# Opening projections ordered by token half, and sixteen identity transposes while the inputs load

## The diff under test

TensorE's loop over the two halves moves outside the loop over the contraction steps, so the first half's nine output products are complete before the second half begins; the waits for the low parts stand in the first half alone. Ahead of the loops TensorE transposes the identity sixteen times, into banks `pj0` and `pj1`, which the first product of each then overwrites. It waits for `const_ok` 5, the count after GpSimd has written the identity.

```diff
             @block.tensor
             def _(pe):
-                for k in range(DK):
-                    pe.wait_ge(low, k + 2)
-                    for n in range(2):
-                        half = slice(n * BANK, (n + 1) * BANK)
+                pe.wait_ge(const_ok, 5)
+                for i in range(16):
+                    pe.transpose(pj[i % 2][:, 0:P], keep.ident[:], keep.ident[:])
+                for n in range(2):
+                    half = slice(n * BANK, (n + 1) * BANK)
+                    for k in range(DK):
+                        if n == 0:
+                            pe.wait_ge(low, k + 2)
                         for t, (c, m) in enumerate(tiles):
                             h, l = wd_h[:, k, c:c + m], wd_l[:, k, c:c + m]
                             last = three(pe, pj[3 * n + t][0:m, :], [(h, xT_h[:, k, half]), (h, xT_l[:, k, half]), (l, xT_h[:, k, half])],
```

## The computation

```python
c_q = hidden_states @ w_q_down              # (1024, 512) @ (512, 192)
c_kv = hidden_states @ w_kv_down            # (512, 64)
k_rope = (hidden_states @ w_k_rope)[:, None]  # (512, 64)
...
k_rope = _apply_rope(k_rope, inv_freq, mscale)
...
scores = jnp.einsum('bhsr,btr->bhst', q_lat, c_kv) + jnp.einsum('bhsd,btd->bhst', q_rope, k_rope[:, 0])
...
x = _layernorm(x + _L0_attn_ref(x, ...), axis=-1)
```

## The kernel as it stood

| | |
|---|---|
| median of the runs | 1512.86 us |
| the profiled execution's own time | 1512.49 us |
| its span | 1510.7 us |
| PE busy | 1422.4 us, 94% |
| DVE busy | 939.8 us, 62% |
| ACT busy | 813.4 us, 54% |
| POOL busy | 533.9 us, 35% |
| mean granted TensorE clock | 0.977 |

### Its profile

How to read it: one execution, slowest core, us unless ns; L and a number is a source line. 1 busy time by engine, 2 the same in 40 slices (tenths; PEclk the granted TensorE clock), 3 DMA queues, 4 the chain that set the end, 5 groups by cost and what they waited for, 6 DMA issues and landing times. The chain is left out here.

```text
span 1510.7 us, 23933 instructions
## 1 busy us (share of the span) xinstructions
PE 1422.4 (94%) x8048; PEld 1011.7 (67%) x8048; DVE 939.8 (62%) x1521; ACT 813.4 (54%) x1731; POOL 533.9 (35%) x495
## 2 busy tenths in 40 slices
PE   5699999999999999999977987999999999999997
PEld 4566776776677777677646874555555558888885
DVE  4455665555566555566668646766666427767967
ACT  3566766666666566666533322565565665333433
POOL 0134454333445443344042134404131024444442
PEclk9799999999999999999989998999999999999998
DMA  5233334333333433332410045534335032000000
GB/s 186 71 47 47 41 50 53 36 48 44 45 41 51 53 35 48 42 40 38 87 56 1 1 56 71 71 44 62 53 53 107 34 118 120 1 0 1 3 25 28
DMA packets 61666, 75.90 MB, mean 50 GB/s; under 512 B 20641, under 2 KB 42145, under 8 KB 60705
## 3 DMA queue, kind: packets, MB, share of 16 engines
q1 hardware_dynamic: 57248, 64.55, 24.6%
q0 software_dynamic: 4352, 10.49, 5.1%
HBM read 42.49 MB, written 2.10 MB: 30 GB/s over the span
## 5 line engine op out<-in xcount | busy, mean ns | idle before, releaser
L1682 DVE TENSOR_REDUCE pm<-l_sm 128x2 f32<-128x1024 f32 (+1 forms) x192 | 178.5, 956 | 96.0 <-PE l_sm L1556 59.9
L1642 ACT ACTIVATE l_probs<-l_banks 128x512 f32<-128x512 f32 (+3 forms) x366 | 165.6, 495 | 134.1 <-PE l_banks L1586 83.0
L666 ACT ACTIVATE probs<-sc,nmax 128x128 f32<-128x128 f32 (+7 forms) x256 | 190.1, 743 | 72.1 <-DVE nmax L750 68.1
L750 DVE TENSOR_REDUCE nmax<-sc 128x1 f32<-128x128 f32 (+7 forms) x256 | 193.5, 756 | 32.6 <-PE sc L493 27.1
L674 ACT COPY pt<-tb 128x512 f32<-128x512 f32 (+3 forms) x256 | 129.3, 505 | 151.1 <-PE tb L507 150.1
L507 PE MATMUL tb<-ident,probs 128*128 128x128 f32 x1152 | 172.5, 275 | 2.1 <-ACT pt L674 1.1
L78 PE MATMUL sc<-k_h,q_h 128*128 128x512 f32 (+4 forms) x384 | 144.4, 376 | 10.5 <-DVE q_l L774 8.7
L507 PEld LDWEIGHTS tb<-ident,probs 128*128 128x128 f32 x1152 | 132.1, 141 | 13.5 <-DVE pt L758 3.8
L1583 PE MATMUL l_banks<-qk_bufs 128*128 128x512 f32 (+3 forms) x366 | 134.8, 410 | 0.8 <-ACT l_probs L1642 0.4
L529 PE MATMUL mb<-pt,ckv 128*64 128x512 f32 (+2 forms) x736 | 131.7, 493 | 3.2 <-DVE x_tok L740 2.9
L78 PE MATMUL sc<-k_h,q_l 128*128 128x512 f32 (+4 forms) x384 | 132.4, 345 | 0.0
(11 more groups left out here) (288 smaller groups left out, 3107.7 us busy)
## 6 DMA issues: line engine op xcount, KB each, us to landing
gated_late<-in_gated SPq DMA_DIRECT2D x11, 768.0 KB, 13.2
wout<-in_w_out SPq DMA_DIRECT2D x16, 512.0 KB, 4.4
late<-late SPq DMA_DIRECT2D x128, 64.0 KB, 2.0
rb<-rT SPq DMA_DIRECT2D x248, 32.0 KB, 4.5
qk_bufs<-late SPq DMA_DIRECT2D x96, 64.0 KB, 5.7
qk_bufs<-late POOLq DMA_DIRECT2D x96, 64.0 KB, 6.7
nope_t<-in_nope_by_dim SPq DMA_DIRECT2D x16, 192.0 KB, 3.9
late<-in_gated SPq DMA_DIRECT2D x3, 768.0 KB, 7.9
```

Of the source, the lines that this page charges most:

```text
L666: act.activation(prob_row(n, s), score_row(n)[0], ACT.Exp, bias=nmax[:, s:s + 1], accum_out=ssum[:, n:n + 1]).then_inc(exped, 1)
L750: dve.tensor_reduce(nmax[:, n % 4:n % 4 + 1], row, axes, ALU.max, negate=True).then_inc(negmax, 1)
L1642: act.activation(probs[(NC * g + c) % RING][:, h, 0:w], e_slot(g, n)[:, 0:w], ACT.Exp).then_inc(exped, 1)
L1682: dve.tensor_reduce(pm[g % 2][:, :, s, i, half], slot(("m", g, n))[:, :, 0:w], AX.X, ALU.max, negate=True).then_inc(freed, 1)
```

## On the chip

About level: a run takes 0.23% less time than it did.

The change makes the kernel 3.35 us faster: 1509.01 us, the median of 20 runs (1504.34 to 1510.87), against 1512.36 us before (20 runs, 1510.41 to 1513.32). The ratio is 0.9977 with a 95% interval of 0.997 to 0.9984. The profiled executions, 1508.52 and 1512.49 us, differ by 3.97 us.

What follows compares the result with a forecast made beforehand. VectorE's two turns over the token halves were taken to bound the opening. Loop order, 3.6 us, and the opening at 2.4 GHz, 2.0 us, ended the second turn 5.6 us earlier, giving 1507.3 us, range 1504.5 to 1510.0.

Steps and rivals of the forecast that it cites:

- What bounds the opening: VectorE's two 5.6 us turns over the token halves end the stage, 24.33 to 35.60 us; the first half's tile comes late.
- The sum: Loop order alone: VectorE's first turn starts at 18.1 us, its second runs 26.4 to 32.0, worth 3.6 us.
- That the second turn would then wait for TensorE: VectorE's first turn is over at 23.8 us; its second waits for its own tile, unchanged in order, until 26.4.
- That the identity turns would keep the opening at 2.4 GHz: Opening matmuls, 8.66 to 13.47 us: 11 steps at 2.4 GHz instead of 1.2, 2.3 us less, 2.0 counted.
- the length of the identity turns: Ahead of the matmuls: sixteen turns of about 0.3 us at 1.2 GHz, about 2.0 to 6.8 us, gap under 2 us.
- without a wait for the low parts: Opening matmuls: low parts come 1.3 us apart, faster than nine matmuls at 2.07 us use them, so no new wait.
- That the gain reaches the end: After VectorE's second turn stages depend only on one another; 5.6 us should reach the end, clock rises shifting a microsecond or so.
- identity turns that don't hold the clock: Opening: if the turns don't raise the clock, the whole kernel takes 1509.3 us.
- the likeliest case: Whole kernel: second turn ends at about 30.0 us, 5.6 us earlier, and the kernel takes 1507.3 us.
- the term of the clock: Opening matmuls: the gain from running at 2.4 GHz behind the identity turns, 2.0 us counted.
- faster by over 0.2%: Whole kernel: this outcome had chance 0.85, against 0.12 for within 0.2% and 0.03 for slower.
- The rival, a lower clock in the first attention rounds: First attention rounds: shorter opening leaves TensorE at 1.2 GHz longer, giving back the gain and more, 1516 us; slower 0.03.

## Looking back

### Why the prediction was mostly right, and where it was not

**What bounds the opening: right.** The prediction read VectorE, not TensorE, as the engine that ends the stage: two turns of 5.6 us, one over each token half (the rotary part and the low parts), back to back from 24.33 to 35.60 us, while the second half's first products were complete at about 26.3. The main cause of the gain is that the last contraction step of the first half no longer stands behind 54 matmuls but behind 27, so VectorE's first turn fits into time in which it had been idle. (The first half has three output tiles and 36 matmuls in all, not nine products as the description of the change has it.) With the loop order changed and no identity turns VectorE's turns started at 18.01 and 26.22 us, where 18.1 and 26.4 were forecast, the next stage at 32.16 instead of 35.92, and the kernel took 1507.69 us against 1512.13, ratio 0.9971 (0.996 to 0.9982). The full change beside it took 1507.68. The sum had 3.6 us for the order and the trace shows 3.76.

**That the second turn would then wait for TensorE: right.** VectorE stands idle for 2.60 us before its second turn. That idleness is why 6.6 us of earlier start became 4.1 us of earlier end: the bound moved from VectorE's work to TensorE's completion of the second half's first output tile, whose place in the order the change leaves alone.

**That the identity turns would keep the opening at 2.4 GHz, worth 2.0 us: wrong.** Put alone ahead of the old loops the sixteen transposes of the identity changed nothing that can be measured (1512.42 against 1512.13 us, ratio 1.0001, 0.9992 to 1.001), and the next stage started 0.5 us earlier. In the two profiles of the full change it started 0.3 and 0.6 us earlier than with the order alone. That they raise the clock was right: in one profile of the full change the last of them lasted 273 ns against 421, and in the other, where all sixteen lasted at least 421, the first matmuls behind them started 0.23 us apart. What failed is that the clock would stay up until the matmuls were under way, and the step behind it is the length of the identity turns. I took one from a group's busy time over its count, 0.15 us at mostly 2.4 GHz, doubled it, and had sixteen of them reach to 6.8 us with a gap under 2 us. They took 3.67 us, 0.21 from one start to the next. The division overstates, since a group's busy time holds the whole duration of its last transpose: six of them in a row at 2.4 GHz were busy for 0.87 us, 0.15 each by the division, but 0.12 from start to start with 0.27 for the last. The identity turns ended at 5.65 us and left a gap of 3.17 us, a length for which the prediction had no row: it had allowed under 2 us and compared it with 6.7.

With eleven more identity turns placed behind the waits for the weights' high and low parts, so that no gap was over 0.65 us, the matmuls ran 0.23 us apart from the first, without a wait for the low parts, as forecast, and in the profile the next stage started at 30.23 us, 1.93 earlier than with the order alone. So 2.0 us was the right size at the next stage for a clock that stays up; the sixteen identity turns did not keep it up. That kernel's median, 1507.42 us, is only 0.27 under that of the order alone, with intervals that overlap (0.9956 to 0.9978 and 0.996 to 0.9982 of the time before), so that the 2 us reach the end isn't shown. Which gap between 0.65 and 3.17 us the clock would have outlasted wasn't tried.

In the Trainium skill, TensorE: Matmul & The Clock Gate, section "Part 1: The HAM clock gate (the "warmup" mystery)", half rate is the default, which activity releases and idleness brings back, and the number of slow matmuls of one kernel differs from run to run. The traces agree: two executions of the full change, with the same instructions, had their slow matmuls from 9.6 to 13.0 us in one and from 8.8 to 11.8 us in the other.

**That the gain reaches the end: right in kind, blurred in size.** In the first profile of the change 4.08 us at the next stage became 4.0 us at the end. In the profile of the order alone the first attention score starts 3.75 us earlier than before (52.13 to 55.88), the last transposed probabilities of the latent attention, the first layer's, start 3.3 us earlier (750.1 to 753.4), and the span is 7.4 us shorter (1503.3 to 1510.7); the extra 3.5 us are there by the first scores of the second attention (893.0 to 899.8). Nothing of the change acts between 750 and 893 us, and TensorE's mean granted clock is 0.92 in that stretch in both. What moves it there from one execution to the next was not isolated. Single times of either kernel spread over up to 6.5 us (1504.34 to 1510.87 after, 1507.86 to 1514.38 before, beside the other kernels), and the intervals of the two ratios, 0.997 to 0.9984 and 0.9963 to 0.9981, overlap, so a gain of 3.35 us in one set and of 4.45 us in the other don't contradict each other.

**The time.** 1509.01 us lies in the forecast range of 1504.5 to 1510.0, and is closer to the 1509.3 given for identity turns that don't hold the clock than to the likeliest case of 1507.3. The range was wide enough for both, so hitting it says nothing for the term of the clock. A gain of 5.6 us was forecast, from a time before of 1512.86 us that 20 runs put at 1512.36, and 3.35 measured; the term for the clock was 2.0 of the forecast, and the traces show 0.3 to 0.6 of it. That the full change took 1507.68 us beside the other kernels, close to 1507.3, is luck: the order alone took 1507.69 there. The measured gain is 0.23%, with an interval of 0.16 to 0.30%, so "faster by over 0.2%" holds for the median alone.

**The rival, a lower clock in the first attention rounds: it didn't come.** From the first attention score the clock stayed at the 1.2 GHz level for 8.7 us before the change and for 9.1 us after it, so the low stretch kept its length and moved with the work. Before, then after (stretch, PE, PEld, DVE, ACT, POOL busy; granted clock; DMA share; GB/s):

```profile
55.88:64.60 8.72, 8.63 (x35) 7.57 (x35) 3.98 (x10) 4.70 (x17) 1.45 (x2) 0.50 0.00 0
64.70:80.00 15.30, 15.30 (x90) 12.44 (x90) 8.18 (x18) 12.47 (x27) 8.90 (x7) 1.00 0.42 66
```

```profile
51.80:60.90 9.10, 9.02 (x35) 7.95 (x36) 4.33 (x11) 4.76 (x18) 1.45 (x2) 0.50 0.02 4
61.00:80.00 19.00, 19.00 (x113) 14.61 (x112) 8.77 (x19) 14.45 (x30) 11.48 (x9) 1.00 0.47 61
```

Over the fixed stretch of 60 to 80 us the mean is 0.98 after the change and 0.88 before, only because the work, and the rise with it, comes some 4 us sooner.

### What to carry to other kernels

When the stage behind a contraction is slower than what is left of the contraction, finish one output half fully before starting the next, so that the evacuating engine starts early; the gain is the idle time of that engine that gets used, up to the point where it waits for the last products. Dummy work that is to hold TensorE's clock has to reach up to the real work: here gaps of 3.17 and 3.42 us lost the clock and gaps of up to 0.65 us kept it, once the dummy work stood behind the waits for the real work's inputs. Count its length from start-to-start steps in a long row, not from a group's busy time over its count, and check in the time that the faster stage pays: here 1.9 us at the next stage didn't show in the median.

### What the runs showed of the hardware that was not expected

Transposes of the identity alone raised TensorE's clock, and in the two profiles of the full change it fell again with 3.2 and 3.4 us of idleness behind them: once 0.8 us after the first matmul and once before it. In the first of these all sixteen transposes had run at the 1.2 GHz level (421 ns or more) and the next matmul, 3.17 us later, found the 2.4 GHz level, so the clock rose while TensorE was idle.

A mean granted clock of 1.00 doesn't prove full speed at the head of a trace. The windows view gives, for the kernel before and the kernel after, over the same stretch (PE, PEld, DVE, ACT, POOL busy; granted clock; DMA share; GB/s):

```profile
9.60:13.00 3.40, 3.40 (x9) 2.32 (x8) 3.18 (x3) 1.90 (x2) 0.00 (x0) 1.00 1.06 375
```

```profile
9.60:13.00 3.40, 3.40 (x9) 2.30 (x8) 3.12 (x3) 2.20 (x3) 0.00 (x0) 0.50 1.07 383
```

In both the matmuls are 0.43 us apart. The kernel after shows the same within one trace: from 0 to 8 us, with all sixteen transposes at the 1.2 GHz level, the column gives 1.00 too:

```profile
0.00:8.00 8.00, 3.67 (x16) 3.27 (x16) 1.93 (x2) 3.59 (x3) 1.86 (x12) 1.00 0.74 257
```

The rows agree with a column that reads 1.00 up to the first recorded change of the clock: the kernel before had had no rise yet at 13 us, the kernel after had. The step between starts is the safer reading.
